# Scan on eight cores: the cell's update e stands ahead of the clip of h on VectorE

**Profiler page.** One profiled execution on the slowest core, in us unless ns is written; L12 is line 12 of the kernel. 1 busy time (PEld: TensorE's weight loads), 2 busy tenths in 40 slices (PEclk: granted clock), 3 DMA queues, 4 the chain that ended last, 5 costly groups with the idle time before them and its releaser, 6 DMA issues.

```text
span 727.3 us, 41994 instructions; the slowest of 8 cores (723.8 to 727.3 us)
## 1 busy us (share of the span) xinstructions
PE 601.2 (83%) x15970; PEld 517.3 (71%) x15970; DVE 566.8 (78%) x3869; ACT 295.2 (41%) x1644; POOL 359.8 (49%) x1482
## 2 busy tenths in 40 slices
PE   7899754788989889888888899999999888989733
PEld 3346433678878788778777788888888777878621
DVE  4564749898888888887777788877888998887645
ACT  2455332335645335534334344433334443433221
POOL 4579774555444444454445455444445554451140
PEclk9999755555555555555555555555555555555555
DMA  6830000000000000000000000000000000000000
GB/s 160 302 122 2 1 1 3 4 4 5 5 4 5 4 5 5 5 5 5 4 5 5 5 5 5 5 3 5 4 5 5 5 5 4 4 5 11 2 0 7
DMA packets 4733, 13.47 MB, mean 19 GB/s; under 512 B 946, under 2 KB 2290, under 8 KB 4404
## 3 DMA queue, kind: packets, MB, share of 16 engines
q1 hardware_dynamic: 4384, 10.60, 4.8%
q10 hardware_dynamic: 148, 0.20, 0.1%
HBM read 10.54 MB, written 0.26 MB: 15 GB/s over the span
## 4 chain that ended last, share of the span: by engine, by line
DVE 36%; PE 24%; ACT 14%; issue 9%; POOL 2%; DVEq 0%; POOLq 0%; ACTq 0%
PE s_ps L1482 10%; ACT r_th L1377 8%; DVE r_rec L1703 8%; DVE r_rec L1692 7%; DVE r_th_mid L1678 5%; DVE r_rec L1684 4%; PE s_ps L1501 4%; ACT r_sq L1380 3%; DVE c_diff L1749 2%; ACT c_n L1445 2%; PE s_ps L2138 2%; PE s_ps L1571 2%; PE s_ps L1610 1%; DVE c_e L1754 1%; DVE c_n_in L1744 1%
## 5 line engine op out<-in xcount | busy, mean ns | idle before, releaser
L1482 PE MATMUL s_ps<-r_th,w_c_mid 128*128 128x2 bf16 x2048 | 177.5, 170 | 63.1 <-ACT r_th L1377 61.9
L1377 ACT ACTIVATE r_th<-r_rec 128x4 f32<-128x4 f32 x512 | 105.5, 206 | 262.0 <-DVE r_rec L1703 258.2
L1482 PEld LDWEIGHTS s_ps<-r_th,w_c_mid 128*128 128x128 bf16 x2048 | 136.2, 104 | 94.6 <-ACT r_th L1377 85.1
L1324 POOL TENSOR_TENSOR r_scaled<-r_coef,r_rec 128x8 f32<-128x8 f32 x512 | 103.4, 202 | 171.3 <-DVE r_rec L1692 86.2
L1482 PE MATMUL s_ps<-r_th,w_c_hi 128*128 128x2 bf16 x2048 | 166.8, 165 | 0.0
L1337 POOL TENSOR_TENSOR r_rec<-r_scaled,r_rec 128x8 f32<-128x8 f32 x512 | 105.1, 205 | 97.7 <-DVE r_rec L1707 32.6
L1501 PE MATMUL s_ps<-hidden,w_hh_hi 128*128 128x2 bf16 x1536 | 145.6, 165 | 3.2 <-DVE hidden L1726 3.2
L1501 PE MATMUL s_ps<-hidden,w_hh_mid 128*128 128x2 bf16 x1536 | 145.3, 165 | 0.0
L1482 PEld LDWEIGHTS s_ps<-r_th,w_c_hi 128*128 128x128 bf16 x2048 | 141.8, 107 | 0.2
L1501 PE MATMUL s_ps<-c_h_mid,w_hh_hi 128*128 128x2 bf16 x1536 | 134.6, 165 | 0.0
L1482 PE MATMUL s_ps<-r_th_mid,w_c_hi 128*128 128x2 bf16 x2048 | 126.7, 166 | 0.2
(11 more groups left out here) (341 smaller groups left out, 1550.9 us busy)
## 6 DMA issues: line engine op xcount, KB each, us to landing
l_w<-in_w_gate_up SPq DMA_DIRECT2D x1, 1408.0 KB, 19.4
g_w_f<-in_gate_w SPq DMA_DIRECT2D x1, 768.0 KB, 7.6
g_w_f<-in_up_w SPq DMA_DIRECT2D x1, 768.0 KB, 9.7
g_w_f<-in_down_w SPq DMA_DIRECT2D x1, 768.0 KB, 11.6
g_ih<-in_w_ih SPq DMA_DIRECT2D x1, 768.0 KB, 13.1
c_w<-in_w_hh SPq DMA_DIRECT2D x1, 768.0 KB, 16.2
l_qkv<-in_w_qkv SPq DMA_DIRECT2D x1, 768.0 KB, 21.3
l_w<-in_w_down SPq DMA_DIRECT2D x1, 704.0 KB, 21.0
```

What stands on the lines that cost most here:

```text
L1324: TT(scaled[:], coef[:, i], h_i, ALU.mult).then_inc(scaled_ready, 1)
L1377: nc.scalar.activation(th[:], q, ACT.Tanh).then_inc(tanh_ready, 1)
L1482: return nc.tensor.matmul(out[:, n * B:(n + 1) * B], w[:, m, n * P:(n + 1) * P], x[:, m], start=False, stop=True, skip_group_check=True)
```

**Timings so far.**

- time, median of 3 (lowest, highest): 730.34 us (730.16, 730.39)
- the profiled execution: time, span of its slowest core: 729.07 us, 727.3 us
- spans of the 8 cores: 723.8 to 727.3 us
- busy share: TensorE, VectorE, GpSimd, ScalarE: 83%, 78%, 49%, 41%
- chain that ended last, by engine: DVE 36%, PE 24%, ACT 14%, issue 9%, POOL 2%
- `state` (L1703): count, first and last start: 512, at 110.6 and 661.3 us
- mean granted TensorE clock, all cores: 0.515 to 0.559

**Computes.**

```python
# oscillator: q, p are [32->2 per core, 256]; one step of the scan
def _derivative(q, p, drive, coupling, bias):
    i_couple = jnp.tanh(q) @ coupling.T
    dq = q - q ** 3 / 3.0 - p + drive + i_couple + bias
    dp = EPSILON * (q + ALPHA - BETA * p)
    return (dq, dp)
...
q_next = q + DT / 6.0 * (dq1 + 2 * dq2 + 2 * dq3 + dq4)
p_next = p + DT / 6.0 * (dp1 + 2 * dp2 + 2 * dp3 + dp4)
q_next = jnp.clip(q_next, -CLAMP, CLAMP)
p_next = jnp.clip(p_next, -CLAMP, CLAMP)

# cell: one step of the scan
r = jax.nn.sigmoid(i_r + h_r)
z = jax.nn.sigmoid(i_z + h_z)
n = jnp.tanh(i_n + r * h_n)
h_new = (1.0 - z) * n + z * h
```

**Modification.** The order of two instructions in slot 3.

Inside slot 3, `update` (e) is issued ahead of `clipped_h` and no longer behind it. Both still stand between `sums` and `state`. Nothing else is moved: in the first steps, in which there is no cell yet, `drives` still comes behind the clip.

```diff
@@ -1902,11 +1902,11 @@
                         between(t, i)
                     if now < S:
                         sums(now, i)
-                        if i == 3:
-                            clipped_h(now)
                     if t >= 0:
                         after(t, i)
-                    elif 4 * now + i < 4 * (S // DRIVE_STEPS - 1):
+                    if now < S and i == 3:
+                        clipped_h(now)
+                    if t < 0 and 4 * now + i < 4 * (S // DRIVE_STEPS - 1):
                         drives(4 + 4 * now + i)
                     tiles_at(now, i, LATE)
                     if now < S:
```

**Forecast.** The prediction took the scan, a loop of short waits closed by VectorE's state instruction, as the bound, not TensorE. 121 steps times 0.08 us gave 9.7 us, 730.3 - 9.7 = 720.6; it forecast 720.8 us, between 717.0 and 726.0.

**Outcome.** New time over old: 0.9895, so faster.

| | before | after |
|---|---|---|
| time, median (lowest, highest) | 730.25 us (729.88, 730.39), 4 runs | 722.83 us (721.28, 723.28), 4 runs |
| ratio, 95% interval | | 0.9895 (0.9878 to 0.9913) |
| profiled execution: time, span of its slowest core | 729.07, 727.3 us | 723.28, 721.5 us |
| busy: TensorE, VectorE | 601.2, 566.8 us | 600.0, 559.8 us |
| last `state` (L1703) starts at, on core 2 of both | 661.34 us | 653.66 us |

The kernel is 7.4 us faster. All of it lies in the scan: the first `state` starts at 110.6 and 110.8 us on core 2, the last one 7.7 us earlier.

The account below looks back on a forecast made before the run.

Parts of the forecast that it names:

- State comes 0.08 us earlier, 0.11 at most: Slot 3: with e moved into VectorE's 0.20 us wait for sums, state follows the clip directly, at 400.64 to 400.67.
- TensorE was not the limit: Slot 3: the last coupling matmuls end at 400.57, 0.18 us before state starts, so TensorE does not hold state.
- e can start at about 400.44 to 400.48: Slot 3: e's inputs are ready by then, tanh of z ending at 400.19 and the difference at 400.40.
- the clip stays at 400.56: Slot 3: the clip of h keeps its start, 0.20 us behind sums, since it still waits for sums.
- the sum of 0.08 us a step: Slot 3, holding oscillator and cell in 121 steps: 121 times 0.08 us gives 9.7 us gained.
- its two spacings: Slot 3 before the change: e starts 0.08 us behind the clip, and state 0.11 us behind e.
- GpSimd's wait for the clip is not lengthened: Slot 3: the clip of h keeps its start, so GpSimd, which waits for it, starts no later.
- The clip of q, the next tanh and the new hidden state all hang on state and move with it: Behind state of slot 3: all three follow state, which was to come 0.08 us earlier, 0.11 at most.
- The forecast's way to a slower kernel: Steps with more TensorE work: late tanh of z makes e hold clip and state; 735 us; slower by over 0.2%: 0.06.
- the 0.04 us that the forecast gave for such a step: If e started 0.2 us later than 400.44, state would fall near 400.79, 0.04 us behind its old start.
- the 9.7 us of the sum: Slot 3 gain over 121 steps at 0.08 us; bound 13.3 us, about half of 9.7 if TensorE or GpSimd limits.
- the sum's 720.6 us: Whole kernel: 730.3 us less the 9.7 us gain in slot 3.

**Why the prediction came out near the measured time, and which term it missed.**

The cause of the outcome: e (`update`, of the cell) stood between the clip of h and `state`, on the loop that the oscillator's next tanh waits for, while 0.20 us earlier VectorE had started nothing for want of `sums`. Moved into that wait, e costs the loop little: `state` starts 0.308 us behind `sums` in the mean and no longer 0.396. That is 0.088 us in each of 120 steps, 10.6 us. With e put into another wait instead, the one of the clip of q for `state`, the kernel took 720.62 us, so it is the wait that pays and not an earlier e. The whole gain is smaller, 7.4 us, because the clip of q, which moved with `state`, ran into an instruction of GpSimd and 3.3 us went back.

- "State comes 0.08 us earlier, 0.11 at most", in 121 steps: right, measured 0.088. TensorE was not the limit in the usual step, as foreseen, though it is near now: its coupling matmuls end 0.09 us before `state` starts, and ended 0.18 us before it.
- "e can start at about 400.44 to 400.48" (0.08 to 0.12 us behind `sums`) and "the clip stays at 400.56" (0.20 behind it): too early. e starts 0.148 us behind `sums` and pushes the clip of h from 0.202 to 0.229. In the usual step the difference that e reads ends only 0.04 us behind the start of `sums`. In the four steps in which `sums` came late and the difference was long done, e started 0.10 to 0.11 and the clip 0.20 us behind `sums`. This costs about 0.027 us a step. That `state` came on time all the same is luck: it starts 0.079 us behind the clip in the mean, where the sum of 0.08 us a step had used the wider of its two spacings, 0.11.
- "GpSimd's wait for the clip is not lengthened": nearly so. The clip, and with it GpSimd's product, starts 0.027 us later behind `sums`.
- "The clip of q, the next tanh and the new hidden state all hang on state and move with it": this is the step that failed. They move, but the clip of q moves into GpSimd's product of the next slot (h times a coefficient). The product hangs on the clip of h, which did not come earlier. In most steps the product started 0.13 us ahead of the clip of q before the change, and 0.01 to 0.03 us ahead after it. The clip of q then takes 0.20 us and no longer 0.17, the square waits for it, and cube, `sums` and `state` of slot 0 follow, `state` 0.028 us later in the mean: 3.3 us in 120 steps. With the product moved out of the way (it waited for `sums` only, and the clip of h was left out of this term) the kernel took 719.99 us in place of 722.83, and the clip was back at 0.17 us; the same edit in the old order changed nothing (729.68 against 729.94 us). With the product held back until the clip of q had started, the clip was at 0.17 us too, but the terms that GpSimd forms came too late, and the kernel took 724.10 us.
- The Trainium skill, SBUF — State Buffer, section "Who interferes with whom", states that VectorE and GpSimd share a pair of SBUF ports, that a `tensor_scalar` can take it for a two-port mode, and that whoever issues first holds it while the other blocks. The trace agrees on who loses: with the product 0.01 to 0.03 us ahead the clip is 0.03 us longer, with the clip 0.10 us ahead the product keeps its 0.20 us. That the meeting lengthens the clip is shown by the runs; that it is the ports is not shown by any of them.
- The forecast's way to a slower kernel, a late tanh of z that holds e, the clip and `state`, exists but is rare. On core 2 it ends late enough in 3 of 120 steps to leave VectorE idle before e, 0.55 us in all. In two of them e, then behind the clip, had waited for the same tanh in the kernel before as well, and `state` now starts 0.05 and 0.07 us later behind `sums` than it did (0.635 against 0.589 us, 0.489 against 0.419), near the 0.04 us that the forecast gave for such a step.

The measured 722.8 us is 2.0 us above the 720.8 us forecast: about 0.9 us more gained in slot 3 than the 9.7 us of the sum, and 3.3 us given back that the sum did not have. On top of the sum's 720.6 us that makes 723.0 us, near the 722.8 us measured. That the first term hides a part of the second is luck.

**What to carry to other kernels.**

On an engine that issues in order, look for pairs in which an instruction waits for the one just ahead of it; here such a wait is 0.20 us from start to start, and an independent instruction of 0.16 us fits in and all but disappears from the loop (0.088 us of the 0.11 that it had taken). Then write down everything that is released by what did not move, and ask what it will run beside now: here the other engine's next instruction stayed where it was and the moved chain ran into it. With GpSimd's product out of the way the same reordering was worth 9.7 us and not 7.4, but that product read h before its clip. A kernel that must keep the clip in this term has to find the room elsewhere; putting e behind `state` brought 720.62 us with every term as it was.

**What the runs showed of the hardware that was not expected.**

- How much a 128x4 fp32 `tensor_scalar` of VectorE grows depends on the lead of GpSimd's `tensor_tensor` of 0.20 us. Wherever this product starts 0.014 to 0.047 us ahead of the clip of q, on all eight cores and in all the runs, the clip ends 0.221 to 0.228 us behind the start of the product, whatever the lead: a lead of 0.018 us makes it 0.205 us long, 0.026 us 0.197, 0.040 us 0.182. In the few cases with a lead of 0.05 to 0.06 us it takes 0.169 to 0.174 us, which is its usual length. At a lead of 0.13 us, as in the kernel before, nothing is lost, although the product has 0.07 us left by its record. The Trainium skill, SBUF — State Buffer, section "Who interferes with whom", has the loser block until the other instruction is over. An estimate by that rule, with the whole 0.17 us of the clip behind the end of the product, would be 0.24 us for the clip in this case and about 0.35 us at a lead of 0.02 us. The runs show less of it, and the measurement decides, with the reserve that a GpSimd record is rough.
- An instruction with two fp32 inputs in SBUF is touched too, if less: e took 0.180 us in place of 0.163 when the product started 0.03 to 0.04 us before it, and so ended 0.215 to 0.220 us behind the start of the product. The Trainium skill, SBUF — State Buffer, section "Who interferes with whom", states such a contention for an instruction of VectorE with two SBUF inputs against a GpSimd instruction that reads SBUF; the trace agrees that such a pair costs time.
- The kernel before has the collision in a few steps of its own: the clip of q took 0.20 us in the steps 4 to 6, which have neither the cell's e nor `drives` between the clip of h and `state`. There the product starts 0.03 us ahead of the clip of q.
